# Sweep 1 of a two-sweep attention in tiles of 32 queries of four heads, causal masks as contraction rows, maxima sent untransposed and by half

**Profiler page.** How to read it: one execution, slowest core, us unless ns; L and a number is a source line. 1 busy time by engine, 2 the same in 40 slices (tenths; PEclk the granted TensorE clock), 3 DMA queues, 4 the chain that set the end, 5 groups by cost and what they waited for, 6 DMA issues and landing times.

```text
span 594.3 us, 12838 instructions
## 1 busy us (share of the span) xinstructions
PE 569.4 (96%) x5065; PEld 320.6 (54%) x5065; DVE 458.8 (77%) x1073; ACT 384.4 (65%) x834; POOL 90.3 (15%) x200
## 2 busy tenths in 40 slices
PE   7678999999999999999999999999999999999997
PEld 6555564545554555545465555555554645454347
DVE  2457799887889899888889999888888988885102
ACT  2323427566777686776777776867676775767961
POOL 5402131100011311210202123100002020100101
PEclk8878799999999999999999999999999999999999
DMA  6011110010000010011000110111010100000000
GB/s 186 6 63 66 81 50 2 20 51 9 35 15 29 29 60 3 24 51 37 22 21 25 40 44 3 39 50 41 4 40 4 40 3 19 3 2 2 18 2 19
DMA packets 16975, 18.65 MB, mean 31 GB/s; under 512 B 2427, under 2 KB 14555, under 8 KB 16915
## 3 DMA queue, kind: packets, MB, share of 16 engines
q1 hardware_dynamic: 16243, 17.47, 8.9%
q10 hardware_dynamic: 672, 0.36, 0.2%
HBM read 11.90 MB, written 5.24 MB: 29 GB/s over the span
## 4 chain that ended last, share of the span: by engine, by line
PE 81%; ACT 7%; DVE 4%; DMA 4%; issue 2%; SPq 1%; POOL 1%; POOLq 0%; ACTq 0%
PE o_ps L771 23%; PE st L745 21%; PE s1p L721 20%; PE st L749 5%; PE s1p L724 4%; ACT probs L865 4%; PE misc L652 3%; DVE mx_pair L1018 2%; ACT z L847 2%; PE misc L647 1%; DMA q_sb<-q_parts_dram 1%; DMA wkv<-in_w_kv 1%; PE misc L682 1%; DMA q_parts_dram<-q_parts 1%; PE st L757 1%
## 5 line engine op out<-in xcount | busy, mean ns | idle before, releaser
L865 ACT ACTIVATE probs<-st 128x512 f32<-128x512 f32 (+2 forms) x640 | 311.3, 563 | 137.7 <-PE st L749 83.4
L1018 DVE TENSOR_REDUCE mx_pair<-s1p 128x1 f32<-128x512 f32 (+3 forms) x432 | 260.5, 661 | 43.1 <-PE s1p L721 24.7
L721 PE MATMUL s1p<-k_sb,q_sb 72*128 72x512 bf16 (+3 forms) x768 | 226.5, 331 | 3.5 <-issue 2.6
L745 PE MATMUL st<-q_sb,k_sb 75*128 75x512 bf16 (+3 forms) x768 | 224.0, 330 | 4.3 <-ACT probs L865 2.3
L771 PE MATMUL o_ps<-probs,v_sb 128*32 128x512 f32 (+3 forms) x1536 | 144.8, 495 | 0.0
L1018 DVE TENSOR_REDUCE mx<-s1p 128x2 f32<-128x256 f32 (+2 forms) x192 | 104.9, 593 | 25.9 <-PE s1p L724 25.1
L721 PEld LDWEIGHTS s1p<-k_sb,q_sb 72*128 72x128 bf16 x768 | 74.7, 100 | 80.0 <-DVE mx_pair L1018 24.3
L745 PEld LDWEIGHTS st<-q_sb,k_sb 75*128 75x128 bf16 x768 | 74.3, 98 | 69.9 <-ACT probs L865 27.4
L749 PE MATMUL st<-causal,ident 128*128 128x128 bf16 x512 | 102.3, 222 | 0.0
L724 PE MATMUL s1p<-ident,causal 128*128 128x128 bf16 x512 | 101.5, 222 | 0.0
L771 PEld LDWEIGHTS o_ps<-probs,v_sb 128*32 128x32 f32 x1536 | 40.2, 109 | 65.7 <-issue 57.2
(11 more groups left out here) (107 smaller groups left out, 307.0 us busy)
## 6 DMA issues: line engine op xcount, KB each, us to landing
q_sb<-q_parts_dram SPq DMA_DIRECT2D x31, 288.0 KB
q_parts_dram<-q_parts SPq DMA_DIRECT2D x24, 128.0 KB
x_sb<-in_x SPq DMA_DIRECT2D x8, 256.0 KB, 4.5
out<-out_sb SPq DMA_DIRECT2D x8, 256.0 KB, 2.3
q_sb<-mT SPq DMA_DIRECT2D x14, 24.0 KB
const<-in_consts SPq DMA_DIRECT2D x1, 320.0 KB, 5.0
q_sb<-q_parts SPq DMA_DIRECT2D x5, 32.0 KB
q_sb<-q_parts ACTq DMA_DIRECT2D x4, 32.0 KB
```

The costliest lines, as they stand in the source:

```text
L721: last = mm(ps[:, e * width:(e + 1) * width], queries[:, h0 + e, at:at + P], k_sb[0:ROWS, b, lo:lo + width], start=True, stop=not diagonal)
L745: last = mm(ps[:, e * w:(e + 1) * w], k_sb[0:ROWS_MAX, b, P * ki:P * ki + P], q_sb[0:ROWS_MAX, slot, c, h0 + e, first:BLK], start=True, st ...
L865: nc.scalar.activation(probs[:, s % PROBS, h0:h0 + per, 0:w], st[n % 3][:, 0:per * w].rearrange("p (e w) -> p e w", e=per), ACT.Exp, scale ...
L1018: v.tensor_reduce(dst, s1p[n % 3][:, 0:heads * width].rearrange("p (e w) -> p e w", e=heads), axis=AX.X, op=ALU.max, negate=True).then_inc ...
```

**Starting point.**

- median of 3 runs: 595.36 us
- profiled execution, its own time: 596.07 us
- span in the profile: 594.3 us
- TensorE matmul busy: 569.4 us (96%)
- VectorE busy: 458.8 us (77%)
- ScalarE busy: 384.4 us (65%)
- GpSimd busy: 90.3 us (15%)
- TensorE on the chain that ended last: 81%

**Computes.**

```python
# x: (4, 1024, 128) f32; 16 heads of 8 channels; one k and one v for all heads
x = x + 0.5 * ffn(layernorm(x))          # ffn: real(ifft(fft(x) @ w)) + bias, in effect one 128x128 matrix
h = layernorm(x)
latent = h @ Wc_down                     # 64 wide
q = (latent @ Wq_up).reshape(B, T, 16, 8)
k, v = split(latent @ Wkv_up)            # 8 channels each
att = einsum('bthd,bsd->bhts', q, k) / sqrt(8)
att = softmax(where(causal, att, -inf))
x = x + einsum('bhts,bsd->bthd', att, v).reshape(B, T, C) @ Wc_proj
x = x + 0.5 * ffn(layernorm(x))
```

**Patch.** Sweep 1 takes 32 queries of four heads as one stationary operand of 128 columns. The keys that such a tile meets end at its own 32 queries, so its width grows in steps of 32, and two early tiles share one PSUM tile. Per unit this is 48 matmuls of 17,152 columns and 40 reductions; before it was 48 of 18,432, 32 mask matmuls of 128, and 39 reductions.

The mask matmuls of both sweeps are gone. The queries get 32 more contraction rows (one-hot by the query's place), and copies of the keys (`kd_sb`, one for each group of 32 queries, made by DMA for each block of 512 keys) hold the mask in these rows. Contraction is over 104 rows in sweep 1 and 107 in sweep 2. The constant rows are loaded at the start.

Queries lie interleaved in `q_sb`, so that the three parts of the maxima go from `m_parts` to their rows by three DMAs, without transpose and copy. Diagonal tiles of sweep 2 read their queries, and write their probabilities, in steps. Maxima go by half for every unit, before only for the first and the last. All widths and contractions that the reference asks for stay.

```diff
-HALVED = (0, UNITS - 1)
+FINE = 32
+FINES = P // FINE
+HALF = BLK // FINE
+ROWS_FINE = ROWS + FINE
+ROWS_MAX = ROWS_FINE + PARTS
+COPY_AT = [FINES * P * i * (i + 1) // 2 for i in range(TILES + 1)]
+COPY_SLOTS = 4
+HALVED = range(UNITS)
...
+def copy_tiles(c):
+    out = [(c, c, f, 2, FINE * (f + 2)) for f in range(0, HALF // 2, 2)]
+    return out + [(c, c, f, 1, FINE * (f + 1)) for f in range(HALF // 2, HALF)]
+S1 = copy_tiles(0)
+N1_HALF = len(S1)
+S1 += [(1, 0, f, 1, BLK) for f in range(HALF)] + copy_tiles(1)
...
 def s2_tiles():
     for s, (_, u, c, ki, w, first) in enumerate(GROUP):
-        per = 1 if w > 256 else 2
-        out += [(s, h, per) for h in range(0, GH, per)]
+        if diagonal_group(s):
+            out.append((s, 0, GH, P, True))
+            w -= P
+        per = min(GH, BLK // w) if w else GH
+        if w:
+            out += [(s, h, per, w, False) for h in range(0, GH, per)]
...
+        def key_copies(queue, j):
+            for i in range(TILES):
+                width = P * (i + 1)
+                queue.dma_start(
+                    kd_sb[0:ROWS, slot, COPY_AT[i]:COPY_AT[i + 1]].rearrange("r (f t) -> r f t", t=width),
+                    k_sb[0:ROWS, b, BLK * c:BLK * c + width].unsqueeze(1).broadcast_to([ROWS, FINES, width])
+                    ).then_inc(kd_loaded[j], 16)
...
 max_rows:
-                    sp.dma_start(q_sb[ROWS:ROWS_MAX, slot, :, :, :].rearrange("a c h t -> a (c h t)"), mT[turn][:, :]
-                                 ).then_inc(max_loaded[slot], 16)
+                for c in (0, 1) if part == 2 else (part,):
+                    for a in range(PARTS):
+                        sp.dma_start(q_sb[ROWS_FINE + a:ROWS_FINE + a + 1, slot, c, :, :].rearrange("a h t -> a (h t)"),
+                                     m_parts[turn][:, c, a, :]).then_inc(max_loaded[slot][c], 16)
...
+            def fine_queries(rows, slot, c, fine):
+                return q_sb[0:rows, slot, c, :, :].rearrange("r h (j f) -> r f (h j)", f=HALF)[:, fine, :]
 sweep1:
-                for e in range(heads):
-                    last = mm(ps[:, e * width:(e + 1) * width], queries[:, h0 + e, at:at + P],
-                              k_sb[0:ROWS, b, lo:lo + width], start=True, stop=not diagonal)
-                    if diagonal:
-                        last = mm(ps[:, (e + 1) * width - P:(e + 1) * width], causal16[:, :],
-                                  ident16[:, :], start=False, stop=True)
+                for e in range(fines):
+                    if c and not copied:
+                        last = mm(ps[:, :], fine_queries(ROWS, slot, 1, fine), k_sb[0:ROWS, b, 0:BLK],
+                                  start=True, stop=True)
+                    else:
+                        at = copy_columns(fine + e)
+                        last = mm(ps[:, width * e:width * (e + 1)], fine_queries(ROWS_FINE, slot, c, fine + e),
+                                  kd_sb[0:ROWS_FINE, (2 * b + c) % COPY_SLOTS, at:at + width], start=True, stop=True)
 scores:
-                    if ki >= 4 * c:
-                        last = mm(ps[:, e * w:e * w + P], ident16[:, :], causal16[:, :],
-                                  start=False, stop=True)
+                if diagonal:
+                    for f in range(FINES):
+                        keys = COPY_AT[i] + f * P * (i + 1) + P * i
+                        last = mm(ps[:, P * f:P * (f + 1)], kd_sb[0:ROWS_MAX, (2 * b + c) % COPY_SLOTS, keys:keys + P],
+                                  fine_queries(ROWS_MAX, slot, c, first // FINE + f), start=True, stop=True)
...
 exponential:
+                    if diagonal:
+                        dst = all_[:, :, :, 0:FINES].rearrange("k h j f -> k f h j")
+                        src = ps[:, :].rearrange("k (f h j) -> k f h j", f=FINES, h=GH)
```

More of the change, by code:

```diff
@@ L30 @@
 HIDE = -1e38
-C_ID, C_COS, C_SIN, C_NSIN, C_CAUSAL, C_ALL = 0, 128, 256, 384, 512, 640
+C_ID, C_COS, C_SIN, C_NSIN, C_ALL = 0, 128, 256, 384, 512
 def constants():
@@ L42, in constants, with causal_rows, copy_columns @@
     c[:, C_NSIN:C_NSIN + P] = -np.sin(turn)
-    c[:, C_CAUSAL:C_CAUSAL + P] = np.where(j[:, None] > j[None, :], HIDE, 0.0)
     return c.astype(np.float32)
[L47 to L59, removed]
+def causal_rows():
+    keep, hide = np.float32([1.0, HIDE]).view(np.uint32) >> 16
+    r = np.arange(FINE)
+    queries = np.where(np.arange(BLK)[None, :] // HALF == r[:, None], keep, 0)
+    keys = np.full((FINE + PARTS, BLK), keep)
+    keys[:FINE] = 0
+    copies = np.full((FINE + PARTS, COPY_AT[-1]), keep)
+    for i in range(TILES):
+        late = np.arange(P * (i + 1)) - P * i
+        for f in range(FINES):
+            at = COPY_AT[i] + f * P * (i + 1)
+            copies[:FINE, at:at + P * (i + 1)] = np.where(late[None, :] > FINE * f + r[:, None], hide, 0)
+    return [a.astype(np.uint16) for a in (queries, keys, copies)]
+def copy_columns(fine):
+    i = fine // FINES
+    return COPY_AT[i] + fine % FINES * P * (i + 1)
+def copy_tiles(c):
[4 more added lines that the diff above has]
+S1 += [(1, 0, f, 1, BLK) for f in range(HALF)] + copy_tiles(1)
 N1 = len(S1)
-N1_HALF = sum(t[0] < NT // 2 for t in S1)
 def s1_order():
@@ L87, with diagonal_group @@
 CHUNKS, GROUP = s2_groups()
+def diagonal_group(s):
+    return GROUP[s][3] >= TILES * GROUP[s][2]
 def s2_tiles():
@@ L102 @@
            for u in range(UNITS) for c in range(2)}
-def max_count(u, part):
-    before = sum(2 if v in HALVED else 1 for v in range(u % SLOTS, u, SLOTS))
-    return 16 * (before + (part + 1 if u in HALVED else 1))
 SECOND = {("zT", 1), ("ffn", 1), ("kv", 0), ("kT", 0)}
@@ L197, in after @@
             if name == "kT":
-                self.k_at[j] = done
+                self.copy_keys(j)
             self.chain(rest, j, finish, done)
@@ L225, in store, with copy_keys @@
         self.at(self.pe + STORE_STEP, lambda: self.load(j))
+    def copy_keys(self, j):
+        last = LAST_ST[GROUPS * (j // 2 - 2) + GROUPS - 1, j % 2] if j >= COPY_SLOTS else 0
+        if self.n_st < last:
+            self.at(self.pe + .5, lambda: self.copy_keys(j))
+        elif last and self.exp_end[last - 1] > self.pe:
+            self.at(self.exp_end[last - 1], lambda: self.copy_keys(j))
+        else:
+            self.items.append(("sp", "copy", j))
+            self.k_at[j] = self.pe + COPY_STEP
     def load(self, j):
@@ L252, in maxima @@
         done = self.on_pool(self.on_dve(self.dve, DVE_STEP["max"]) + .1, POOL_STEP["max"]) + .1
[L254 to L258, removed]
+        self.items.append(("sp", "max", u, part))
+        for c in range(2) if part == 2 else (part,):
+            self.max_at[u, c] = done + MAX_STEP
     def s1_ready(self):
@@ L275, in run_s1 @@
         u, t = S1_ORDER[n]
-        tb, lo, width, h0, heads, diagonal = S1[t]
+        fines, width = S1[t][3:]
+        columns = fines * width
         self.items.append(("s1", n, u, t))
-        self.pe += heads * (width / 2400 + .005 + (.058 if diagonal else 0))
-        self.red_end.append(self.on_dve(self.pe + HAND, .09 + heads * width / 960))
+        self.pe += columns / 2400 + .015 * fines
+        self.red_end.append(self.on_dve(self.pe + HAND, .09 + columns / 960))
         self.n_s1 += 1
@@ L289, in st_ready @@
             return None
-        s, h0, per = ST[n]
+        s = ST[n][0]
         _, u, c, ki, w, first = GROUP[s]
@@ L300, in run_st @@
         n = self.n_st
-        s, h0, per = ST[n]
-        _, u, c, ki, w, first = GROUP[s]
+        s, h0, per, w, diagonal = ST[n]
         self.items.append(("st", n))
-        self.pe += per * (w / 2400 + .005 + (.058 if ki >= 4 * c else 0))
+        self.pe += per * (w / 2400 + .01)
         slot = self.pv_end.get(s - PROBS, 0.0)
@@ L438, in macaron_program @@
         const = sb("const", [P, C_ALL])
-        ident, cos, sin, nsin, causal = (
-            const[:, c:c + P] for c in (C_ID, C_COS, C_SIN, C_NSIN, C_CAUSAL))
+        ident, cos, sin, nsin = (const[:, c:c + P] for c in (C_ID, C_COS, C_SIN, C_NSIN))
         ident16 = sb("ident16", [P, P], bf16)
         ones16 = sb("ones16", [P, P], bf16)
-        causal16 = sb("causal16", [P, P], bf16)
         wr, wi = sb("wr", [P, D]), sb("wi", [P, D])
@@ L454, in macaron_program @@
         q_sb = sb("q_sb", [ROWS_MAX, SLOTS, 2, GH, BLK], bf16)
-        k_sb = sb("k_sb", [ROWS_ALL, B, T], bf16)
+        k_sb = sb("k_sb", [ROWS_MAX, B, T], bf16)
+        kd_sb = sb("kd_sb", [ROWS_MAX, COPY_SLOTS, COPY_AT[-1]], bf16)
         v_sb = sb("v_sb", [P, B, NT, 32])
@@ L466, in macaron_program @@
         o_turned = twice("o_turned", [P, GROUPS, NT * 2, 32])
[L467 to L472, removed]
+        mx, mx_pair = sb("mx", [P, 2, 2, HALF]), sb("mx_pair", [P, 2, 2, HALF])
+        m_rest = sb("m_rest", [P, 2, HALF])
+        m_parts = twice("m_parts", [P, 2, PARTS, HALF], bf16)
         xb, z1, z2 = (twice(n, [P, TILES, D]) for n in ("xb", "z1", "z2"))
@@ L487, in macaron_program @@
```

(138 more changed lines are left out.)

86 lines of the change are left out of this document (42 added, 44 removed).

**Predicted.** TensorE was taken to bound the kernel wherever both sweeps run. The sum was 595 - 68 (TensorE's saving) + 14 (waits as VectorE's load rises) + 4 (later start) = 545 us, with a range of 524 to 574 us.

**After the run.** Run time went up by 15.1%.

The changed kernel takes 687.16 us (median of 4 runs, 681.4 to 687.64), the kernel before 595.88 us in the same comparison: a ratio of 1.1511, 95% interval 1.1446 to 1.1577. It is 91 us slower, where 545 us had been forecast.

What follows compares the result with a forecast made beforehand.

Steps and rivals of the forecast that it cites:

- TensorE's own saving: Both sweeps on TensorE: about 60 us from removed mask matmuls plus 9 us from fewer sweep 1 columns, about 68 us.
- the way to a slower kernel: Stepped access at double cost: 31 us on sweep 2's diagonal matmuls, ScalarE at its limit; about 605 us, slower chance 0.06.
- the milder form: Stepped reads slow only TensorE, giving about 565 us and setting the upper part of the range.
- waits, for which the sum had 14 us: VectorE needs about 85 us of every 88.5 us; sweep 1's three PSUM banks cannot hide every wait, losing 14 us.
- the forecast had 25: VectorE's reductions shrink only with the columns, by 7%: some 25 us, or 4 us in each 100 us.
- The sum had 4 us: Sweep 1 starts later because the first key copies must land after k; 4 us added.

**Why the prediction was wrong.**

The change took all mask matmuls away and let sweep 1 end at the diagonal; the forecast was 545 us, the kernel before took 595.88 us, the kernel after 687.16 us.

**The main cause.** The 512 diagonal score matmuls of sweep 2 now read their moving operand, 128 queries, in steps of 32 bytes, and each holds TensorE for 0.23 us; a matmul of 128 neighbouring columns holds it for 0.06 us. 512 times 0.17 us is 87 us. With neighbouring queries read in their place, and nothing else changed but the scale of the exponentials, the kernel took 599.13 us: 88 us less. The scale by itself changed nothing (689.1 us, one run).

**The second cause.** The 128 exponentials of the diagonal tiles write in steps of 16 to 64 bytes and take 1.03 to 1.17 us each; the mean of all 512-element exponentials of ScalarE rose from 606 to 737 ns. With these writes made neighbouring alone the kernel took 648.31 us, 39 us less; with the queries already neighbouring the same edit was worth 19 us (599.13 to 580.01 us). The two causes together account for 107 us. Singly they come to 127 us, so some 20 us belong to whichever is removed first. The granted clock fits this: from 100 to 500 us it averaged 0.93 in the kernel after, with stretches at 1.2 GHz, and in the four windows of 100 us of that stretch it was 0.98 to 1.00 with either of the two mended alone. That the clock is all of these 20 us was not shown.

**The step that failed.** The forecast priced every remaining matmul by its columns, at the price of neighbouring columns: "TensorE's own saving is therefore about 68 us". The change removes 1,024 matmuls at 0.06 us, that is right; but it also changed the access pattern of the 512 diagonal matmuls of sweep 2, which stay, and that term was set to nothing in the sum. It measured 0.17 us each, 87 us in all, more than everything that was removed. The stepped writes of the exponentials were likewise at nothing. The forecast did name stepped access as the way to a slower kernel, at double the price, 31 us on TensorE, with a chance of 6%. The direction was right, the size was four times the price and not twice, and no row of the kernel before has a stepped moving operand to set it by; a term without a row deserved a wider range and a far larger chance. Even by its own price the range was too narrow: 545 us and 31 us are 576 us, above its upper end of 574 us; the milder form was put at 565 us without a working. The claim in the forecast's slower case that ScalarE would be pushed to its limit did not come about: from 300 to 400 us it was busy for 69 us of 100, since TensorE was slower still; only with neighbouring queries read did it rise to 83.

The Trainium skill, SBUF — State Buffer, section Specifications (TRN2), says that lines in SBUF have 16 bytes, that full bandwidth needs two hits on a line, and that each cross to a new line is penalised. The slow read at 32 bytes agrees with it (0.23 us against 0.06). At 8 bytes, two elements to such a line, the matmul still took 0.11 us, so the measurement decides: two hits on a line were not enough here for full speed.

**What the sum had right and wrong besides.** With the stepped reads and writes taken out the kernel took 580.01 us, 3% faster than before (0.9704, interval 0.965 to 0.9758). The removals are thus worth something, but 16 us and not 50. The larger part of what is missing shows as waits, for which the sum had 14 us; that term was mis-sized too. Three things show in that kernel's trace:

- Waits inside TensorE's busy time. From 100 to 500 us the mean distance from a score matmul of 512 columns to the next instruction rose from 228 to 267 ns in sweep 1 and from 232 to 257 ns in sweep 2, where 218 ns is the undisturbed distance in both kernels. Estimated at 0.43 ns a column (0.11 us for 256), the score and mask matmuls of this stretch were held up for some 15 us before the change and for some 47 us of 400 with both stepped accesses removed. TensorE sheds its work, and then waits; its busy share does not show it.
- VectorE. Its work shrank about as said (435.9 us busy against 458.8, a fall of 23; the forecast had 25). But the sum let it rise to 96% of the middle, at a price of 14 us. From 100 to 500 us it was busy 346.9 of 400 us, 87%, against 88% in the kernel before (350.4 of 400). With its share unchanged, the middle shrinks about as VectorE's own work does, not as TensorE's. Which wait holds both engines there was not isolated.
- The start. The first matmul of sweep 1 began at 41.99 us in the kernel after and at 34.56 us before; it waits for the copies of the keys (the line below). The sum had 4 us, from a plain load that lands in 4.5 us; in the kernel after the same loads land in 10.8 us, with the constant rows loading beside them, but that these are the reason was not tested. At 100 us VectorE had done 51.7 us of work with both stepped accesses removed, against 64.1 us before: 12 us behind.

```profile
41.99 1.34 PE L796 MATMUL s1p<-kd_sb,q_sb 104*128 104x64 bf16 x8 [2.66 <-DMA kd_sb<-k_sb]
```

Weight loads in steps, which the change also brought to sweep 1 (148 ns against 100 ns), cost nothing that the scatter lets one see: without them too the kernel took 576.65 us (0.9666, interval 0.96 to 0.9733), with the two stepped accesses alone removed 580.01 us.

The two windows that show VectorE's share, from 100 to 500 us, before the change and with both stepped accesses removed (PE, PEld, DVE, ACT, POOL, granted clock, DMA share, GB/s):

```profile
100.00:500.00 400.00, 398.32 (x3507) 215.61 (x3505) 350.39 (x782) 287.54 (x625) 54.30 (x123) 1.00 0.09 28
```

```profile
100.00:500.00 400.00, 390.56 (x3116) 204.45 (x3118) 346.86 (x815) 295.63 (x631) 64.95 (x179) 0.99 0.13 37
```

And from the kernel after, the same stretch:

```profile
100.00:500.00 400.00, 390.64 (x2523) 189.06 (x2523) 286.86 (x672) 282.40 (x518) 55.61 (x151) 0.93 0.12 34
```

TensorE looks the same in the last two, 391 of 400 us in flight, but with both stepped accesses removed it issued 593 matmuls more (3,116 against 2,523): a busy share does not tell a fast matmul from a slow one. The count beside it does.

**What to carry to other kernels.**

When a change interleaves a tensor so that one DMA becomes simple, price every instruction that reads or writes that tensor, not only those that vanish: 512 stepped matmuls cost more than 1,024 removed ones gave. Choose the layout so that the moving operand is contiguous and the step falls on the stationary operand, whose slower loads changed the time here by less than the scatter. And do not book the first engine's saving in full where a second one is busy for 87% of the middle: with both stepped accesses removed, 50 us of forecast gain came out as 16, and the rest shows as waits in TensorE's busy time and a later start. Distances between starts show such waits, a busy share does not.

**What was not expected of the hardware.**

- A bf16 moving operand of 128 columns: 0.06 us apart when contiguous, 0.11 us in steps of 8 bytes, 0.23 us in steps of 32 bytes. The last is the same at either level of the granted clock: 0.23 us each at 305.02 us and also at 132.75 us, inside the stretch at 1.2 GHz, and the duration stays between 389 and 427 ns in all 512.

```profile
L820 PE MATMUL st<-q_sb,kd_sb x512: 389/412/427, 59.9 to 664.6; 107*128 107x128 bf16 x171
```

- A bf16 weight load of 128 columns in sweep 1: a mean of 99 ns contiguous, 148 ns in steps of 32 bytes.
- A 512-element f32 exponential that writes single elements in steps of 16 to 64 bytes takes 1.03 to 1.17 us in all 128 cases of the kernel after, against 0.6 us. The timeline of ScalarE after shows one by itself:

```profile
310.24 1.09 ACT L956 ACTIVATE probs<-st 128x512 f32<-128x512 f32 x1 [0.19 <-PE st L820]
```

- The granted clock fell to 1.2 GHz for ten microseconds while TensorE had instructions in flight throughout; from 100 to 500 us it averaged 0.93 in the kernel with slow diagonal matmuls and slow exponentials, and 0.99 to 1.00 with either of the two mended. What in the two together brings it down was not isolated.
